# Identity transposes in TensorE's gaps of the last two steps of a two-layer graph attention kernel

**Trace summary.** The page is one execution under the profiler, slowest core; times in us unless marked ns, Lnnn a source line. Parts: engine busy times, 40 slices in busy tenths (PEclk is TensorE's granted clock), DMA queues, the critical chain, the costliest instruction groups (busy, mean ns, idle before and its releaser), DMA issues.

```text
span 903.0 us, 16867 instructions
## 1 busy us (share of the span) xinstructions
PE 844.2 (93%) x6240; PEld 790.9 (88%) x6240; DVE 703.7 (78%) x1831; ACT 507.8 (56%) x1141; POOL 372.6 (41%) x380
## 2 busy tenths in 40 slices
PE   3689999999999999999999999999999999999864
PEld 3588999999999999999999999999999999999753
DVE  6756879787887978787897978788797878879623
ACT  4344664747565574756556574756657475653523
POOL 5433444343454434345444444444443434543211
PEclk9799999999999999999999999999999999999968
DMA  7010101111110111111101111111011110000000
GB/s 260 26 48 24 28 22 48 48 48 48 47 48 19 30 48 48 47 49 48 28 23 46 48 48 48 48 47 32 18 48 48 48 48 24 1 23 3 1 23 23
DMA packets 27647, 37.37 MB, mean 41 GB/s; under 512 B 944, under 2 KB 18736, under 8 KB 27568
## 3 DMA queue, kind: packets, MB, share of 16 engines
q1 hardware_dynamic: 27568, 36.31, 12.8%
HBM read 27.92 MB, written 8.39 MB: 40 GB/s over the span
## 4 chain that ended last, share of the span: by engine, by line
PE 77%; DVE 17%; ACT 2%; issue 2%; DMA 1%; POOL 1%; SPq 0%; POOLq 0%; DVEq 0%
PE sums L933 42%; PE proj L899 26%; DVE prob L688 6%; PE rows L916 4%; DVE hn L836 3%; DVE z L704 2%; PE turn L952 2%; PE rows L908 2%; PE turn L885 2%; PE turn L989 2%; DVE elu L715 1%; ACT xl L398 1%; DMA o<-in_L_gnn_att_dst 1%; DVE rz L702 1%; DVE prob L615 0%
## 5 line engine op out<-in xcount | busy, mean ns | idle before, releaser
L933 PE MATMUL sums<-y,prob 128*128 128x129 f32 x2048 | 260.7, 280 | 6.3 <-DVE prob L688 5.3
L933 PEld LDWEIGHTS sums<-y,prob 128*128 128x128 f32 x2048 | 244.6, 194 | 15.8 <-DVE prob L688 7.6
L933 PE MATMUL sums<-xl,prob 128*128 128x256 f32 (+1 forms) x1024 | 234.9, 383 | 6.7 <-DVE prob L733 5.0
L688 DVE SCALAR_TENSOR_TENSOR prob<-rows,r,mask 128x512 f32<-128x512 f32 x320 | 223.7, 742 | 1.2 <-PE rows L916 1.0
L933 PEld LDWEIGHTS sums<-xl,prob 128*128 128x128 f32 x1024 | 190.7, 191 | 35.0 <-issue 5.6
L899 PE MATMUL proj<-w,hT 128*128 128x264 f32 (+2 forms) x1152 | 157.8, 293 | 6.4 <-POOL hT L340 6.2
L899 PEld LDWEIGHTS proj<-w,hT 128*128 128x128 f32 x1152 | 147.4, 194 | 9.0 <-POOL hT L340 6.9
L340 POOL TENSOR_TENSOR hT<-whole,hT 128x512 fp32r<-128x512 f32 x64 | 80.2, 1274 | 173.5 <-ACT hT L413 173.5
L398 ACT COPY xl<-proj 128x258 f32<-128x258 f32 (+2 forms) x256 | 95.1, 372 | 61.4 <-PE proj L899 59.4
L349 POOL TENSOR_TENSOR y<-xl,y 128x512 f32<-128x512 f32 x64 | 71.4, 1145 | 139.5 <-ACT y L420 139.5
L340 POOL TENSOR_TENSOR h2T<-whole,h2T 128x512 fp32r<-128x512 f32 x64 | 82.2, 1285 | 81.2 <-ACT h2T L413 81.1
(11 more groups left out here) (80 smaller groups left out, 1018.7 us busy)
## 6 DMA issues: line engine op xcount, KB each, us to landing
adj_in<-in_adj SPq DMA_DIRECT2D x16, 1024.0 KB, 5.1
x_in<-in_x SPq DMA_DIRECT2D x16, 512.0 KB, 3.8
out_x<-o SPq DMA_DIRECT2D x16, 512.0 KB, 2.8
prob<-in_L_gnn_W SPq DMA_DIRECT2D x2, 512.0 KB, 7.1
o<-in_L_gnn_att_src SPq DMA_DIRECT2D x1, 256.0 KB, 4.7
o<-in_L_gnn_att_dst SPq DMA_DIRECT2D x1, 256.0 KB, 6.6
prob<-in_L_gnn_W SPq DMA_DIRECT2D x1, 256.0 KB, 8.9
small<-in_L_gnn_a SPq DMA_DIRECT2D x2, 128.0 KB, 7.6
```

The source lines that it names most:

```text
L688: nc.vector.scalar_tensor_tensor(out=into[:, c, :], in0=rows_b[k][:], scalar=sc.r[:, c, i:i + 1], in1=mask[b.slot][:, c, :], op0=ALU.max, ...
L933: last = nc.tensor.matmul(sums_b[k][:, j * n:(j + 1) * n], weight[:, c, d * P:(d + 1) * P], y(c), start=(c == 0), stop=(c == NC - 1))
```

**Old kernel.**

| what | value |
|---|---|
| time, median of 3 runs | 906.75 us |
| profiled execution, own time | 905.13 us |
| its span in the trace | 903.0 us |
| TensorE matmul (PE) busy | 844.2 us (93% of the span) |
| TensorE weight load (PEld) busy | 790.9 us (88%) |
| VectorE busy | 703.7 us (78%) |
| ScalarE busy | 507.8 us (56%) |
| GpSimd busy | 372.6 us (41%) |
| mean granted TensorE clock | 0.979 of full |
| VectorE row of weights for layer 2, L688 (mean) | 742 ns |
| VectorE row of weights for layer 3, L733 (mean) | 792 ns |

**Reference program.**

```python
h = relu(layernorm(x))
x = x + L0(adj, h)          # GAT with 4 heads of 128, elu, GAT with 1 head of 256
h = relu(layernorm(x))
x = x + L1(h, W, a, adj)    # one more attention layer
# each attention layer:
xl   = h @ W
e    = leaky_relu(score_src[:, :, None] + score_dst[:, None, :])
attn = softmax(where(adj, e, -inf), axis=1)
out  = attn.T @ xl          # L1 applies attn itself, followed by leaky_relu
```

**Change tried.** A helper puts n transposes of the identity into columns 384 to 511 of a projection bank, which nothing reads; they wait for nothing. It acts in steps 16 and 17 alone. In step 16 there are 14 after the transposes that spread q2 (ahead of sum2), 40 between sum2 and the transposes of hn2, and 22 between those and proj3. In step 17 there are 40 between row3 and sum3.

```diff
+            def keep_busy(s, n):
+
+                if not s.front and s.t > 0:
+                    for _ in range(n):
+                        nc.tensor.transpose(proj_b[0][:, 384:512], ident[:], ident[:])
...
                 if s.tail:
                     spread_row(s, "row3", sc3.rel, reach_made[2], s.tail.n + 1)
+                    if not s.back:
+                        keep_busy(s, 40)
...
                 else:
                     spread_q2()
+                    if s.back:
+                        keep_busy(s, 14)
...
                 if s.back:
+                    keep_busy(s, 40)
                     turn_nodes(s, s.back, "hn2", 1, norm2)
+                    keep_busy(s, 22)
```

**Predicted.** The last 50 us were taken as one dependent chain, slowed by a clock that falls in TensorE's waits. Savings of 2.4, 1.6, 0.6 and 0.5 us made 5.1, so about 901.6; expected 901.8 us, range 899.0 to 905.5.

**After the run.** The kernel needs nearly the same time, 0.49% less.

The changed kernel takes 901.42 us (median of 6 runs, 899.69 to 902.91) against 905.84 us for the kernel before beside it (6 runs, 904.13 to 906.87). The ratio is 0.9951 with a 95% interval of 0.9934 to 0.9968: it is faster by 4.4 us, between 2.9 and 6.0.

A forecast was written before the change was run, and what follows sets the result against it.

The forecast's parts named there:

- Proj3 back at full clock: Third projection near the end: its 24 matmuls fall from 5.53 to 3.07 us with the clock full, giving back 2.4 us.
- Sum2, its first chunks still paced by VectorE: Weighted sums of layer 2: three chunks at some 0.7 us, then 26 matmuls, 7.6 us instead of 9.24, saving 1.6 us.
- The first four transposes of hn2: Behind the second norm: four transposes take 0.44 us at full clock instead of half of 1.97, saving another 0.5 us.
- Sum3: Weighted sums of layer 3, paced by 0.85 us a chunk: about 8.1 us instead of 8.79, saving 0.6 us.
- Delay from the fills: In the four waits: fills of 1.5, 4.4, 2.4 and 4.4 us, each a little under its wait, delay nothing.
- The way to the other side: Last chain: clock falls anyway, each 40 transposes take 9.8 us, pushing it back nearly 10; about 914 us; slower given 0.11.
- The partial loss: Before proj3: a remaining idle microsecond lets the clock fall once, leaving some 904 us; no separate chance given.

**Why the prediction was right.**

**The main cause.** The last parts are sum2 (the weighted sums of layer 2), the hn2 transposes behind the second norm, proj3 (the third projection) and sum3 (the weighted sums of layer 3). The change gains because the granted TensorE clock stays at 2.4 GHz through the last two steps. Before, the engine waited 1.68, 4.91, 3.05 and 5.02 us ahead of its last parts, the clock fell to 1.2 GHz in or behind them, and sum2, the hn2 transposes, proj3 and sum3 ran in part or wholly at it. By the shares of the single microseconds it fell at some 857.4, 867.7 and 884.9 us, and from the second fall it stayed down through proj3. After, every window from 856 to 892 us is granted 1.00, and from the q2 transposes to the end the kernel takes 44.40 us instead of 49.02. The measured gain is 4.4 us (905.84 to 901.42). Removing fills brought the low clock and the long durations back together in the part behind them: without the 62 transposes around hn2, proj3 took 4.82 us at a clock that was 0.50 when it began, with them 3.15 at 1.00; without the 14 ahead of sum2, sum2 took 9.27 us, with them 7.84.

**The terms of the sum**, forecast and then measured between the two traces:

- Proj3 back at full clock: 2.4 us forecast, 2.38 measured.
- Sum2, its first chunks still paced by VectorE: 1.6 forecast, 1.40 measured.
- The first four transposes of hn2: 0.5 forecast, 0.44 measured.
- Sum3: 0.6 forecast, 0.40 measured. Its first three chunks came 0.86 us apart, 2.57 us in all, and 26 matmuls took 5.85 us, where the forecast had 2.5 + 5.6.
- Delay from the fills: none forecast, none measured. The fills of 40 take 4.53 us in the timeline, and 0.54 and 0.66 us of idle time remain behind them. Sum2 starts 2.28 us after the transposes ahead of it and sum3 6.65 us after the start of the scores, in the traces before and after alike.

Together that is 5.1 us forecast and 4.62 in the trace; the forecast time of 901.8 us and the measured 901.42 differ by 0.4. That they are so close is in part luck: the forecast subtracts from 906.75 us, and the kernel before took 905.84 beside the kernel after. In gain it is 5.0 us forecast against 4.4.

**The way to the other side did not come about.** It was that the clock falls all the same, a transpose costs 0.25 us, and two fills of 40 push the chain back. Its 914 us counts some 2 us of gain that it doesn't name, as 906.75 + 9.6 is 916.4. No fill of 40 was slow in any of the traces. The price of a slow transpose was about right: with every fill halved, 11 that met the low clock took 2.55 us, 0.23 each. The cost of an overrun is real, too: with every fill doubled the clock stays full, but the stretch from the q2 transposes to the end takes 51.78 us, 2.8 more than before the change, and the one run took 909.94 us.

**The partial loss**, some 904 us if the idle microsecond left before proj3 lets the clock fall once, did not come about either: 1.07 us were left there, and the clock was 1.00 before and behind them.

**What the sum had wrong in kind** is that each part stands by itself. Sum3's term compares with the kernel before, where the clock was back within sum3 by 892 us. With the fills around hn2 alone, proj3 is fast, sum3 comes 1.72 us earlier while the clock comes back some 1.1 us later, so that 6.2 us of sum3 instead of 3.3 run at 1.2 GHz, and sum3 takes 10.19 us instead of 8.79: that kernel gained only 1.5 us. So once proj3 is fast, the last 40 transposes are worth 16.16 - 14.34 = 1.8 us from sum3 to the end, not 0.4; each of the two numbers is from one trace. The gains of the two partial kernels, 1.37 us with the fills around hn2 alone and 2.53 with the other two alone, accordingly fall short of the whole 4.62. The total was right because the change fills all the waits. Why the clock came back later in that execution was not tried.

**The amount.** With half of each fill the kernel kept 1.7 us of the gain. In its profiled execution the clock fell again in or behind waits that stayed idle for 2.73 and 2.84 us, and sum3 took 10.18 us.

**What the change leaves.** The waits before proj2 in the first of the two steps are not filled (0.22, 0.65 and 0.92 us, with a few transposes between). In the profiled executions of six kernels that are the same program up to there, proj2's 48 matmuls took some 7.55 us in four and some 6.5 in two. A difference of 1 us would be a part of the spread of about 3 us between runs of either kernel, which is not shown; filling these waits was not tried.

**What to carry to other kernels.**

Where a chain of dependent work ends a kernel, read the granted clock of each stretch beside the durations: the same 24 matmuls at 5.53 and 3.07 us show what a wait costs after it is over. Work that nothing reads, put in a wait and sized a little below it, gave that back here: 40 transposes of 0.11 us in a wait of about 5, with half a microsecond to spare. Expect the whole gain only with all the waits of the chain filled (two fills of the four gained 1.5 or 2.1 us of 4.4), and size each from the trace: half the fill kept 1.7 us, and twice the fill made the last stretch 2.8 us longer than it had been without any.

**What the runs showed of the hardware.**

Transposes alone held the clock. With every fill doubled, TensorE executed nothing but 132 transposes from 866.47 to 880.79 us, at a granted clock of 1.00 (window of 866 to 881), and proj3 behind them took 3.14 us. They also went with a rise: with half of every fill the clock was 0.50 from 872 to 874 us, 0.68 in the next microsecond and 1.00 in the one in which proj3 began (875.12), and only transposes had run since sum2 ended.

The Trainium skill says otherwise, in "TensorE: Matmul & The Clock Gate", section "Part 4: PE-mode transpose": the full clock does not engage for transposes, since they do not count as busy in the same way. The traces here disagree for these f32 transposes, with the numbers above, and the measurement decides. Whether their rows, named MATMUL, are the mode that the page means, no row shows.

The same waits ahead of proj2 were followed by a fall of the clock in four profiled executions and by none in two. Where it fell, it did so 0.7 to 1.1 us after proj2 had begun, by the shares of the microsecond of the fall (0.88, 0.75, 0.96 and 0.84). The same page of the Trainium skill, "Part 1: The HAM clock gate", says of the rise of the clock that its point differs from run to run. The traces show the same of the fall; that in some runs it does not come at all, the page does not say there.

A fall of the clock was only paid for where work of the chain stood. In the half-filled kernel one fall of some 3 us cost nothing, as the 11 transposes that it slowed to 2.55 us had a wait of 3.4 to run in: from the hn2 transposes to proj3 it took 4.56 us, and 4.57 at full clock. A second fall, which sum3 met, cost 1.8 us.
